# A rounded chain's products side by side: one 256-column matmul for two of 128

## The chip, the cores and the metric

The kernel runs on one core of one Trainium2 chip. The metric is the time of the program on the device in microseconds. Three runs of the kernel before gave 594.59, 587.58 and 593.89; their median is 593.89 us.

## What is computed

x has shape (2, 1024, 128). Three layers are added to it in turn: half a mixture-of-experts feed-forward layer, a "test-time training" attention layer, and the feed-forward layer again. The change lies in the middle one:

```python
x = x + 0.5 * ffn(layernorm(x)); x = x + attn(layernorm(x)); x = x + 0.5 * ffn(layernorm(x))

def attn(x):
    k, v = split(x @ W_KV)                        # swapped so that the 1024 positions come first
    def _mlp(params, h):
        W1, b1, W2, b2 = params
        return silu(h @ W1 + b1) @ W2 + b2
    def loss_fn(params, k_t, v_t):
        return mean((_mlp(params, k_t) - v_t) ** 2)
    def step(params, kvt):                        # one step of gradient descent, LR = 1e-3
        g = grad(loss_fn)(params, *kvt)
        return tuple(p - LR * gp for p, gp in zip(params, g)), None
    params, _ = lax.scan(step, (W1, b1, W2, b2), (k, v))     # 1024 steps, each on 2 rows
    return _mlp(params, x @ W_Q)
```

The scan has 1024 steps in sequence, each of them on two rows of k and v with the weights that the step before left.

## The kernel before, in words

The scan is cut into 16 blocks of 64 steps, 128 rows each. Within a block all rows go through the network at once with the weights at the block's start, and what earlier rows of the same block would have changed in the weights is added as masked products: the hidden layer gets `ed[1]` times k k, the output gets `ed[0]` times a a, the error's way back gets e e times a's rows. One such pass over a block is a step (not one of the reference's). A block is settled by several of them, each with the errors of the pass before it.

A step belongs to a chain (class `Chain`), a set of tiles, semaphores and four PSUM banks. The **rounded chain** `ahead` (banks 0 to 3: `h_bank`, `y_bank`, `d_bank`, `t_bank`) works in float32r, a rounded float32 that TensorE takes in one pass, where float32 takes two; it runs three passes on the next block with old weights. The chains `mid` (rounded) and `final` (float32) work on banks 4 to 7 and make the present block's three passes; `mid` makes the first. After the third the weights are moved.

A step on the engines:

- TensorE, `pe_h`: hidden layer, k times w1 plus `ed[1]` times kk. ScalarE, `act_silu`: a = silu, th = tanh.
- TensorE, `pe_y`: `ed[0]` times aa, w2 times a (the output product), then the transposes of a and of th into `t_bank`, and the product a a into `h_bank`.
- ScalarE, `act_rows`: copies the transposed a to `rows`. VectorE, `dve_e`: e (output minus v), then `aa` (a a out of `h_bank`, masked), then `u` (from `rows` and the transposed th).
- GpSimd, `pool_slope`: slope from u and rows.
- TensorE, `pe_da`: ee times rows, plus w2t times e, into `d_bank`. `pe_products`: e e into `y_bank`, the transpose of e into `t_bank`; ScalarE, `act_erows`, copies that to `ed[0]`.
- VectorE, `dve_d`: d = `ed[1]` from slope and `d_bank`. `dve_ee`: e e out of `y_bank`, masked.

`final` and `mid` have the same, without a a and e e in the last round.

The order on each engine is written out by hand; engines wait for each other by semaphores named after what is done (`rows_done`, `aa_mm`, `da_done`, ...). The first four passes of the rounded chain (`first_steps`) are interleaved with the products that make k and v. Then come 16 turns, one for each block, of three rounds: round r has the present block's pass r (late: `mid` for r = 0, `final` for 1 and 2) and the rounded chain's pass r on the next block (early), the last turn only the late ones. VectorE's order in a round is: `dve_e` late, `dve_e` early, `dve_d` and `dve_ee` late, `dve_d` and `dve_ee` early; after three rounds `update_params` moves the weights of `final`, `mid` and `ahead` in a run of small instructions (line 1406). In a chain's bank different engines are kept apart by waits: ScalarE copies rows before VectorE reads the transposed th of the same bank.

In the trace every product made by `mm` has line 1117. Tiles are known by name: `ahead_a` alone is a a, `ahead_e` alone e e, `ahead_a,ahead_w` the output product, `rounded,ahead_ed` the second term of the hidden layer, `mid_ed` and `last_ed` the `ed` of the other two chains; `sq` holds all th, u and slope and what `final` has for a and e; `stage` holds k, v and others, `rounded` the rounded k and kk. Lines: the transposes 1011 (a), 1013 (th), 1032 (e); silu 1063, tanh 1064; rows 1069; e 1086, aa 1090, u 1093; d 1100, ee 1107; slope 1112.

Of the kernel before, what the change touches and what calls it, by code (L numbers as in the profile page):

```python
# [15 lines left out]
P = 128  # L16
# [38 lines left out]
class Chain:  # L55
# [6 lines left out]
    k: Any  # L62
    kk: Any
    a: Any
    th: Any
    rows: Any
    e: Any
# [45 lines left out]
def mk_macaron(nc, x, wq, wkv, w1, b1, w2, w2t, b2, router, experts, out):  # L113
# [20 lines left out]
    with ExitStack() as ctx:  # L134
        def sb(name, shape, dt=F32):
            return ctx.enter_context(nc.sbuf_tensor(name, shape, dt))
# [4 lines left out]
        def sem(name):  # L141
# [87 lines left out]
        y_rows = stage[:, NT * ROW:NT * ROW + TOPK * T].rearrange("p (k n) -> p k n", k=TOPK)  # L229
        q_out = stage[:, 4 * T:4 * T + 2 * COLS].rearrange("p (b n) -> p b n", n=COLS)  # L230
        ahead_ed = sb("ahead_ed", [P, 3, 2, P], F32R)
        ahead_a, ahead_e, ahead_w1, ahead_w2 = (
            sb(n, [P, P], F32R) for n in ("ahead_a", "ahead_e", "ahead_w1", "ahead_w2"))
        ahead_aa, ahead_ee = (sb(n, [P, 3, P], F32R) for n in ("ahead_aa", "ahead_ee"))
        ahead_w2t = sb("ahead_w2t", [P, P], F32R)
        ahead_rows = sb("ahead_rows", [P, P + 2], F32R)
        ahead_th, ahead_u, ahead_slope, last_a, last_e, last_th, last_u, last_slope = (
            sq[:, n // FJ, n % FJ * P:(n % FJ + 1) * P] for n in range(8))
# [119 lines left out]
        def chain_sems(name):  # L358
# [9 lines left out]
        ahead = Chain(bank[0], bank[1], bank[2], bank[3], k_r, kk_r, ahead_a[:], ahead_th[:], ahead_rows, ahead_e[:],  # L368
                      ahead_ed, ahead_aa, ahead_ee, ahead_u[:], ahead_slope[:], ahead_w1[:], ahead_w2[:],
                      ahead_w2t[:], ahead_b1[:], ahead_b1_half[:], ahead_b2[:], **chain_sems("ahead"))  # L370
        final = Chain(bank[4], bank[5], bank[6], bank[7], k_t, kk, last_a[:], last_th[:], last_rows, last_e[:],
                      last_ed, last_aa, last_ee, last_u[:], last_slope[:], w1_sb[:], w2_sb[:],
                      w2t_sb[:], b1_sb[:], b1_half[:], b2_sb[:], **chain_sems("final"))

# [562 lines left out]
        def turn_steps(turn):  # L937
# [7 lines left out]
                early.append(Step(ahead, n + r, n + r, turn + 1, r, early[-1] if r else None))  # L945
            return late, early if turn < NBLK - 1 else []

        def as_kind(step, ap):

            return ap.bitcast(F32) if step.chain is final and step.old.chain is not final else ap  # L950
# [35 lines left out]
        def pe_y(pe, step, turn):  # L986
            x, old = step.chain, step.old
            fresh = is_fresh(step)
            if step.m:
                pe.wait_ge(x.ee_done, step.m)  # L990
            if old is not None:
                if turn > 0 and x is not ahead:
                    pe.wait_ge(params_done, params_at(turn, "b1"))
                pe.wait_ge(old.chain.erows_done, old.n + 1)
                if fresh:
                    pe.wait_ge(old.chain.aa_done, old.m + 1)
                mm(x.y_bank, as_kind(step, old.chain.ed[:, old.to, 0, :]), as_kind(step, old.chain.aa[:, old.to, :]),
                   stop=False)
            pe.wait_ge(x.a_done, step.n + 1)
            if fresh:  # L1000
                pe.wait_ge(params_done, params_for(step, turn, "w2"))
            elif old.chain is mid and turn:
                pe.wait_ge(params_done, params_at(turn, "w2"))
            mm(x.y_bank, x.w2, x.a, start=old is None).then_inc(x.y_done, 1)
            if fresh:
                pe.wait_ge(params_done, params_for(step, turn, "w2t"))
            elif old.chain is mid and turn:
                pe.wait_ge(params_done, params_at(turn, "w2t"))
            if step.n:
                pe.wait_ge(x.erows_done, step.n)  # L1010
            nc.tensor.transpose(x.t_bank[:, 0:P], x.a.bitcast(F32), ident[:])  # L1011
            pe.wait_ge(x.th_done, step.n + 1)
            nc.tensor.transpose(x.t_bank[:, P:2 * P], x.th, ident[:]).then_inc(x.t_done, 1)  # L1013
# [12 lines left out]
        def pe_products(pe, step):  # L1026
            x = step.chain
            if step.products:
                mm(x.y_bank, x.e, x.e).then_inc(x.ee_mm, 1)
            pe.wait_ge(x.rows_done, step.n + 1)  # L1030
            pe.wait_ge(x.u_done, step.n + 1)
            nc.tensor.transpose(x.t_bank[:, 2 * P:3 * P], x.e.bitcast(F32), ident[:]).then_inc(x.et_done, 1)

        def bias_bank(x):

            return x.y_bank if x is final else x.d_bank
# [34 lines left out]
        def act_erows(act, step, turn):  # L1071
            x = step.chain
            act.wait_ge(x.et_done, step.n + 1)
            if x is final and turn:
                if step.to == ROUNDS - 2:
                    act.wait_ge(gap_made, turn)
                elif step.to == ROUNDS - 1:
                    act.wait_ge(new_squared, turn + 1)
            nc.scalar.copy(x.ed[:, step.to, 0, :], x.t_bank[:, 2 * P:3 * P]).then_inc(x.erows_done, 1)

        def dve_e(dve, step, turn):
            x = step.chain
            dve.wait_ge(x.y_done, step.n + 1)
            if is_fresh(step) and (x is ahead or turn):
                dve.wait_ge(params_done, params_at(turn, "ahead_b2" if x is ahead else "b2"))
            nc.vector.scalar_tensor_tensor(x.e, x.y_bank[:, 0:P], x.b2, v_t[:, col(step.block)], ALU.add,  # L1086
                                           ALU.subtract).then_inc(x.e_done, 1)
            if step.products:
                dve.wait_ge(x.aa_mm, step.m + 1)
                nc.vector.scalar_tensor_tensor(x.aa[:, step.to, :], x.h_bank[:, 0:P], 1.0, mask, ALU.add,  # L1090
                                               ALU.mult).then_inc(x.aa_done, 1)
            dve.wait_ge(x.rows_done, step.n + 1)
            nc.vector.scalar_tensor_tensor(x.u, x.rows[:, 0:P].bitcast(F32), 1.0, x.t_bank[:, P:2 * P], ALU.subtract,  # L1093
                                           ALU.mult).then_inc(x.u_done, 1)

        def dve_d(dve, step):
# [285 lines left out]
        def _(dve):  # L1382
# [8 lines left out]
                    nc.vector.tensor_tensor(w, w, sums, ALU.subtract).then_inc(signal, 1)  # L1391

            def start_params():
                nc.vector.tensor_scalar(b1_half[:], b1_sb[:], 0.5, None, ALU.mult).then_inc(params_done, 1)
                nc.vector.tensor_copy(ahead_w1[:], w1_sb[:]).then_inc(params_done, 1)
                nc.vector.tensor_scalar(ahead_b1_half[:], b1_sb[:], 0.5, None, ALU.mult).then_inc(params_done, 1)
                nc.vector.tensor_copy(ahead_b1[:], b1_sb[:]).then_inc(params_done, 1)
                nc.vector.tensor_copy(ahead_w2[:], w2_sb[:]).then_inc(params_done, 1)
                nc.vector.tensor_copy(ahead_b2[:], b2_sb[:]).then_inc(params_done, 1)
                nc.vector.tensor_copy(ahead_w2t[:], w2t_sb[:]).then_inc(params_done, 1)  # L1400
# [7 lines left out]
            def update_params(turn, more):  # L1408
# [17 lines left out]
                if more:  # L1426
                    dve.wait_ge(ahead_upd1, turn + 2)
                    if turn >= 0:
                        dve.wait_ge(params_done, params_at(turn + 1, "w2t"))
                    moved_by(a.w1, a.d_bank[:, 0:P], 0.5 * GRAD, f.w1)  # L1430
                    moved_by(a.b1_half, a.d_bank[:, P:P + 1], 0.25 * GRAD, f.b1_half)
                    moved_by(a.b1, a.d_bank[:, P:P + 1], 0.5 * GRAD, f.b1)
# [353 lines left out]
```

## Time and profile before

| | |
|---|---|
| median of three runs | 593.89 us (587.58 to 594.59) |
| the profiled execution | 592.42 us, span 590.7 us, mean granted clock 0.909 |
| TensorE busy, its weight loads | 489.1 us (83%), 403.3 us (68%) |
| VectorE, ScalarE, GpSimd busy | 331.5 us (56%), 256.3 us (43%), 245.7 us (42%) |
| DMA over the span | mean 52 GB/s |

The profile was taken from one execution. Busy time counts an engine's instructions from start to end; those of TensorE overlap, and their ends are modelled. The scan runs from about 193 to 399 us; ahead of it and behind it stand the two feed-forward layers. In the scan nearly nothing is moved by DMA. A row of the timeline has start, duration, engine, line, operation and tiles (written <- read), the shape and how many neighbours were merged into it; in brackets the idle time before it and what ended it.

### The profile page before, as it was taken

What the parts mean: (1) busy time and instruction counts of PE and PEld (TensorE: products, weight loads), DVE (VectorE), ACT (ScalarE), POOL (GpSimd) and SP (SyncE); (2) the same over time, 40 slices, a digit from 0 to 9 for tenths busy, and PEclk for the clock granted to TensorE, in tenths of its full rate; (3) what the DMA queues carried; (4) which work ended last, traced back from release to release, by engine and by line L of the source; (5) the groups of instructions that cost most, each with busy time, mean ns of one, the idle gap of its engine ahead of it and who ended that gap; (6) DMA issues with size and microseconds to landing.
All of it is one profiled execution on the core that took longest, in us unless ns stands there. A gap on an engine that the chain in (4) does not pass through costs nothing.

```text
span 590.7 us, 10911 instructions
## 1 busy us (share of the span) xinstructions
PE 489.1 (83%) x3251; PEld 403.3 (68%) x3251; DVE 331.5 (56%) x1249; ACT 256.3 (43%) x693; POOL 245.7 (42%) x366
## 2 busy tenths in 40 slices
PE   8794399999919989999999999988975279999970
PEld 6451159999904778888888888873732047999960
DVE  4941145555438568877787778754762035555533
ACT  3540145555510555555555555545622034545530
POOL 3277404454510325455545554552057701444440
PEclk8876599999978999999999999999779579999995
DMA  9953420100058100000000000000013150101008
GB/s 197 258 199 95 112 55 29 36 31 30 21 147 156 21 0 2 1 2 1 2 2 1 2 1 2 2 2 2 2 36 90 54 140 11 35 28 35 26 19 213
DMA packets 41207, 30.96 MB, mean 52 GB/s; under 512 B 3870, under 2 KB 36773, under 8 KB 41152
## 3 DMA queue, kind: packets, MB, share of 16 engines
q1 hardware_dynamic: 31296, 19.17, 13.9%
q0 software_dynamic: 4544, 8.47, 4.3%
q10 hardware_dynamic: 5312, 2.62, 1.7%
q8 instruction: 30, 0.49, 0.3%
q14 instruction: 25, 0.20, 0.1%
HBM read 15.55 MB, written 15.61 MB: 53 GB/s over the span
## 4 chain that ended last, share of the span: by engine, by line
PE 63%; DVE 12%; ACT 7%; issue 6%; another core or an unknown queue 5%; DMA 3%; POOL 3%; DVEq 1%; ACTq 0%; POOLq 0%
PE bank L1117 13%; PE bank L692 12%; PE bank L679 11%; PE bank L650 6%; PE bank L553 4%; DMA stage<-y_dram 3%; PE bank L1011 2%; ACT ahead_a L1063 2%; PE bank L641 2%; PE bank L572 1%; POOL sq L1112 1%; PE bank L667 1%; ACT sq L1064 1%; PE bank L642 1%
## 5 line engine op out<-in xcount | busy, mean ns | idle before, releaser
L1466 DVE TENSOR_TENSOR sq<-bank,relu 128x512 f32<-128x512 f32 x110 | 76.0, 691 | 147.4 <-ACT relu L783 110.5
L1238 POOL DMA_INDIRECT y_dram<-y_out,stage x78 | 75.7, 970 | 124.8 <-ACT y_out L800 121.7
L783 ACT ACTIVATE relu<-bank 128x512 f32<-128x512 f32 x110 | 65.7, 597 | 128.5 <-remote 49.4
L1233 POOL DMA_INDIRECT slots_dram<-rows,slots x64 | 62.8, 982 | 69.2 <-DVE slots L491 50.3
L692 PE MATMUL bank<-proj_w,sq 128*128 x624 | 86.3, 281 | 3.8 <-DVE sq L1466 3.7
L679 PE MATMUL bank<-tileT,tile_w 128*128 128x128 f32 x624 | 82.1, 275 | 0.0
L692 PEld LDWEIGHTS bank<-proj_w,sq 128*128 128x128 f32 x624 | 75.7, 191 | 7.6 <-issue 4.9
L679 PEld LDWEIGHTS bank<-tileT,tile_w 128*128 128x128 f32 x624 | 75.9, 192 | 1.0 <-issue 1.0
L650 PE MATMUL bank<-sq,proj_w 128*128 128x512 f32 x64 | 42.3, 747 | 33.8 <-issue 17.4
L553 PE MATMUL bank<-ones 128*128 128x512 f32 x60 | 36.3, 756 | 15.2 <-DVE res L1501 12.7
L800 ACT ACTIVATE y_out<-bank,stage 128x128 f32<-128x128 f32 x78 | 28.6, 367 | 34.7 <-PE bank L692 30.8
L650 PEld LDWEIGHTS bank<-sq,proj_w 128*128 128x128 f32 x64 | 12.2, 224 | 44.0 <-issue 22.0
L641 PE MATMUL bank<-rounded,shared_parts 128*128 128x512 f32 x32 | 26.6, 830 | 10.5 <-DVE rounded L1456 6.8
L553 PEld LDWEIGHTS bank<-ones 128*128 128x128 f32 x60 | 13.5, 240 | 29.2 <-issue 13.8
L1478 DVE COPY tile_w<-fc_w 128x512 f32 x78 | 32.5, 417 | 0.0
L1112 POOL TENSOR_TENSOR sq<-sq,ahead_rows 128x128 f32<-128x128 f32 x49 | 22.3, 454 | 16.9 <-DVE sq L1093 16.8
L1112 POOL TENSOR_TENSOR sq<-sq,last_rows 128x128 f32<-128x128 f32 x32 | 14.6, 457 | 32.0 <-DVE sq L1093 32.0
L1013 PE MATMUL bank<-ident,sq 128*128 128x128 f32 x97 | 26.8, 276 | 0.0
L1112 POOL TENSOR_TENSOR sq<-sq,mid_rows 128x128 f32<-128x128 f32 x16 | 7.4, 461 | 46.5 <-DVE sq L1093 46.5
L1086 DVE SCALAR_TENSOR_TENSOR sq<-bank,b_sb,stage 128x128 f32<-128x128 f32 x32 | 11.2, 351 | 22.7 <-PE bank L1117 22.7
L641 PEld LDWEIGHTS bank<-rounded,shared_parts 128*128 128x128 f32 x32 | 7.6, 238 | 21.2 <-issue 12.6
L1100 DVE SCALAR_TENSOR_TENSOR ahead_ed<-sq,bank 128x128 fp32r<-128x128 f32 x49 | 14.1, 287 | 13.5 <-POOL sq L1112 12.7
(282 smaller groups left out, 1235.5 us busy)
## 6 DMA issues: line engine op xcount, KB each, us to landing
slots_dram<-pad SPq DMA_DIRECT2D x2, 2535.0 KB, 16.5
stage<-slots_dram SPq DMA_DIRECT2D x18, 260.0 KB, 5.0
fc_w<-experts SPq DMA_DIRECT2D x1, 2048.0 KB, 14.3
proj_w<-experts SPq DMA_DIRECT2D x1, 2048.0 KB
stage<-y_dram SPq DMA_DIRECT2D x8, 256.0 KB, 5.5
stage<-y_dram ACTq DMA_DIRECT2D x8, 256.0 KB, 6.2
y_dram<-y_out,stage POOLq DMA_INDIRECT x78, 2.2
res<-x SPq DMA_DIRECT2D x4, 256.0 KB, 4.1
```

The costliest lines, as they stand in the source:

```text
L553: nc.tensor.matmul(bank[0][:], ones[:], ones[:].unsqueeze(1).to_broadcast([P, 4, P]), start=True, stop=True)
L641: nc.tensor.matmul(wide, w_hi, lnT_hi[:, cols], start=True, stop=False)
L650: nc.tensor.matmul(bank[4 + g % 2][:], proj_w[:, 0, j * P:(j + 1) * P], sq[:, i % 2, :], start=j == 0, stop=j == FJ - 1).then_inc(proj_don ...
L679: last = nc.tensor.matmul(bank[i % 2][:, f_cols], tile_w[:, i % 2, f_cols], tileT[:, (f * NQ + tile_q(i)) % 2, tile_cols(i)], start=True, ...
L692: last = nc.tensor.matmul(bank[4 + i % 2][:, 0:P], sq[:, i % 2, f_cols], proj_w[:, k, f_cols], start=j == 0, stop=j == FJ - 1)
L783: nc.scalar.activation(relu[:, i % 2, :], bank[i % 2][:], ACT.Relu).then_inc(relu_done, 1)
L1112: nc.gpsimd.tensor_tensor(x.slope, x.u, x.rows[:, 0:P].bitcast(F32), ALU.subtract).then_inc(x.slope_done, 1)
L1117: return nc.tensor.matmul(out_bank[:, 0:P], lhs_t, rhs, start=start, stop=stop)
L1233: nc.gpsimd.indirect_dma_start(to, bass.IndirectOffsetOnAxis(slots[:, n:n + 1], 0), rows[:, k, b, :], None, bounds_check=limit, oob_is_err ...
L1238: nc.gpsimd.indirect_dma_start(y_dram.ap(), bass.IndirectOffsetOnAxis(tiles[:, t, P:P + 1].bitcast(U32), 0), y_out[:, t % YBUFS, :], None, ...
L1466: nc.vector.tensor_tensor(sq[:, i % 2, :], bank[i % 2][:], relu[:, i % 2, :], ALU.mult)\
L1478: nc.vector.tensor_copy(tile_w[:, t % 2, :].rearrange("p (a c) -> p a c", a=1), fc_w[:, experts[stored_as(t)], :]).then_inc(tile_w_copied, 1)
```

## The change

In the rounded chain alone (`merged` is set), a and three other tiles now lie side by side in `ahead_moving`: w2t, e, a rounded identity, a. Two instructions take two neighbours at once as their moving operand: `x.a` against [identity, a] gives the transpose of a and a a, both into `t_bank`; `x.e` against [w2t, e] gives the error's product and e e, both into `d_bank`. The separate products a a and e e are dropped, and so are their semaphores: VectorE's aa waits for `rows_done`, its ee for `da_done`. The transposed th comes behind the merged product, at the third place of `t_bank`, the transposed e at the fourth. In `pe_da` the error's product comes first and the accumulated term (`ee` times `rows`) second. The sums for w1 and b1 go to `y_bank`. VectorE makes the rounded identity once, in `start_params`. The chains `mid` and `final` keep their instructions.

```diff
-        ahead_a, ahead_e, ahead_w1, ahead_w2 = (
-            sb(n, [P, P], F32R) for n in ("ahead_a", "ahead_e", "ahead_w1", "ahead_w2"))
+        ahead_w1, ahead_w2 = (sb(n, [P, P], F32R) for n in ("ahead_w1", "ahead_w2"))
...
-        ahead_w2t = sb("ahead_w2t", [P, P], F32R)
+        ahead_moving = sb("ahead_moving", [P, 4, P], F32R)
+        ahead_w2t, ahead_e, ident_r, ahead_a = (ahead_moving[:, n, :] for n in range(4))
...
+        def part(x, what):
+            at = {"aT": (x.t_bank, 0), "thT": (x.t_bank, 2 if x.merged else 1), "aa": (x.t_bank, 1) if x.merged
+                  else (x.h_bank, 0), "da": (x.d_bank, 0), "ee": (x.d_bank, 1) if x.merged else (x.y_bank, 0),
+                  "eT": (x.t_bank, 3 if x.merged else 2)}
+            into, n = at[what]
+            return into[:, n * P:(n + 1) * P]
+
+        def sums_bank(x):
+            return x.y_bank if x.merged else x.d_bank
...
+            if x.merged:
+                if step.n:
+                    pe.wait_ge(x.erows_done, step.n)
+                nc.tensor.matmul(x.t_bank[:, 0:2 * P], x.a, x.merged[:, 2:4, :], start=True, stop=True)
+                pe.wait_ge(x.th_done, step.n + 1)
+                nc.tensor.transpose(part(x, "thT"), x.th, ident[:]).then_inc(x.t_done, 1)
+                return
...
         def pe_da(pe, step):
             x, old = step.chain, step.old
+            if x.merged:
+                if step.n:
+                    pe.wait_ge(x.d_done, step.n)
+                    pe.wait_ge(x.ee_done, step.m)
+                pe.wait_ge(x.e_done, step.n + 1)
+                done = nc.tensor.matmul(x.d_bank[:, 0:2 * P], x.e, x.merged[:, 0:2, :], start=True,
+                                        stop=old is None)
+                if old is not None:
+                    pe.wait_ge(x.rows_done, step.n + 1)
+                    done = mm(x.d_bank, x.ee[:, old.to, :], x.rows[:, 0:P], start=False)
+                done.then_inc(x.da_done, 1)
+                return
...
-            if step.products:
+            if step.products and not x.merged:
                 mm(x.y_bank, x.e, x.e).then_inc(x.ee_mm, 1)
...
-            weights = mm(x.d_bank, k_rows[:, step.block, :], d_now.bitcast(F32))
+            weights = mm(sums_bank(x), k_rows[:, step.block, :], d_now.bitcast(F32))
...
             if step.products:
-                dve.wait_ge(x.aa_mm, step.m + 1)
-                nc.vector.scalar_tensor_tensor(x.aa[:, step.to, :], x.h_bank[:, 0:P], 1.0, mask, ALU.add,
+                if x.merged:
+                    dve.wait_ge(x.rows_done, step.n + 1)
+                else:
+                    dve.wait_ge(x.aa_mm, step.m + 1)
+                nc.vector.scalar_tensor_tensor(x.aa[:, step.to, :], part(x, "aa"), 1.0, mask, ALU.add,
                                                ALU.mult).then_inc(x.aa_done, 1)
             dve.wait_ge(x.rows_done, step.n + 1)
...
-                dve.wait_ge(x.ee_mm, step.m + 1)
-                nc.vector.tensor_tensor(x.ee[:, step.to, :], x.y_bank[:, 0:P], mask, ALU.mult).then_inc(x.ee_done, 1)
+                if x.merged:
+                    dve.wait_ge(x.da_done, step.n + 1)
+                else:
+                    dve.wait_ge(x.ee_mm, step.m + 1)
+                nc.vector.tensor_tensor(x.ee[:, step.to, :], part(x, "ee"), mask, ALU.mult).then_inc(x.ee_done, 1)
...
             def start_params():
+                nc.vector.tensor_copy(ident_r, ident[:])
```

## Rows read from the trace of the kernel before

**Rows 1.** Stretches: length, busy us (count) by engine, granted clock, DMA share, GB/s

```profile
240.00:300.00 60.00, 57.07 (x450) 52.53 (x449) 46.62 (x218) 33.01 (x125) 31.08 (x57) 1.00 0.01 2
...
430.00:460.00 30.00, 17.14 (x46) 8.93 (x44) 11.85 (x28) 6.20 (x11) 21.32 (x22) 0.81 0.22 67
```

**Rows 2.** Chain of waits, one turn: start, us, what

```profile
259.89 0.21 DVE w2t_sb L1406
...
269.96 0.29 DVE ahead_ed L1100
...
271.63 0.21 DVE w2t_sb L1406
```

**Rows 3.** Timeline, round 0 of one turn: start, us, what

```profile
261.44 0.30 PE L1117 MATMUL bank<-ahead_a,ahead_w 128*128 128x128 f32 x1 [0.50 <-ACT ahead_a L1063]
...
261.71 0.27 PE L1013 MATMUL bank<-ident,sq 128*128 128x128 f32 x1
...
261.78 0.35 DVE L1086 SCALAR_TENSOR_TENSOR ahead_e<-bank,ahead_b,stage 128x128 fp32r<-128x128 f32 x1
...
262.02 0.27 ACT L1069 CAST ahead_rows<-bank 128x128 fp32r<-128x128 f32 x1 [0.42 <-PE bank L1013]
...
262.08 0.29 DVE L1090 SCALAR_TENSOR_TENSOR ahead_aa<-bank,nmask 128x128 fp32r<-128x128 f32 x1
...
262.32 0.29 DVE L1093 SCALAR_TENSOR_TENSOR sq<-ahead_rows,bank 128x128 f32<-128x128 f32 x1
...
262.52 0.28 DVE L1100 SCALAR_TENSOR_TENSOR mid_ed<-sq,bank 128x128 fp32r<-128x128 f32 x1
...
262.69 0.46 POOL L1112 TENSOR_TENSOR sq<-sq,ahead_rows 128x128 f32<-128x128 f32 x1 [0.41 <-DVE sq L1093]
...
262.86 0.30 PEld L1117 LDWEIGHTS bank<-stage,mid_ed 128*128 128x128 f32 x2 [0.20 <-DVE mid_ed L1100]
...
263.24 0.29 DVE L1100 SCALAR_TENSOR_TENSOR ahead_ed<-sq,bank 128x128 fp32r<-128x128 f32 x1 [0.24 <-POOL sq L1112]
```

**Rows 4.** Timeline, round 1 of the same turn

```profile
265.00 0.27 PE L1013 MATMUL bank<-ident,sq 128*128 128x128 f32 x1
...
265.02 0.31 PE L1117 MATMUL bank<-ahead_a 128*128 128x128 f32 x1
...
265.17 0.44 PE L1117 MATMUL bank<-last_rows,mid_ee 128*128 128x128 f32 x2
265.29 0.34 DVE L1086 SCALAR_TENSOR_TENSOR ahead_e<-bank,ahead_b,stage 128x128 fp32r<-128x128 f32 x1
265.31 0.27 ACT L1069 CAST ahead_rows<-bank 128x128 fp32r<-128x128 f32 x1 [0.38 <-PE bank L1013]
...
265.44 0.39 PE L1117 MATMUL bank<-w2t_sb,sq 128*128 128x128 f32 x2
...
265.55 0.28 DVE L1090 SCALAR_TENSOR_TENSOR ahead_aa<-bank,nmask 128x128 fp32r<-128x128 f32 x1
...
265.75 0.27 DVE L1093 SCALAR_TENSOR_TENSOR sq<-ahead_rows,bank 128x128 f32<-128x128 f32 x1
...
266.66 0.29 DVE L1100 SCALAR_TENSOR_TENSOR ahead_ed<-sq,bank 128x128 fp32r<-128x128 f32 x1 [0.16 <-POOL sq L1112]
```

**Rows 5.** Timeline of TensorE, rounded products of 512 columns at either clock

```profile
31.63 0.63 PE L642 MATMUL bank<-rounded,shared_parts 128*128 128x512 f32 x1
32.05 0.63 PE L643 MATMUL bank<-rounded,shared_parts 128*128 128x512 f32 x1
...
42.18 0.40 PE L642 MATMUL bank<-rounded,shared_parts 128*128 128x512 f32 x1
42.41 0.40 PE L643 MATMUL bank<-rounded,shared_parts 128*128 128x512 f32 x1
```

**Rows 6.** Timeline, round 2 of the same turn

```profile
268.58 0.35 DVE L1086 SCALAR_TENSOR_TENSOR ahead_e<-bank,ahead_b,stage 128x128 fp32r<-128x128 f32 x1
268.61 0.27 ACT L1069 CAST ahead_rows<-bank 128x128 fp32r<-128x128 f32 x1 [0.26 <-PE bank L1013]
```

More of the change, by code:

```diff
@@ L64 @@
     a: Any
+    merged: Any
     th: Any
@@ L366, in mk_macaron @@
         slope_u, slope_rows = last_u, last_slope
-        ahead = Chain(bank[0], bank[1], bank[2], bank[3], k_r, kk_r, ahead_a[:], ahead_th[:], ahead_rows, ahead_e[:],
+        ahead = Chain(bank[0], bank[1], bank[2], bank[3], k_r, kk_r, ahead_a, ahead_moving, ahead_th[:], ahead_rows, ahead_e,
                       ahead_ed, ahead_aa, ahead_ee, ahead_u[:], ahead_slope[:], ahead_w1[:], ahead_w2[:],
-                      ahead_w2t[:], ahead_b1[:], ahead_b1_half[:], ahead_b2[:], **chain_sems("ahead"))
-        final = Chain(bank[4], bank[5], bank[6], bank[7], k_t, kk, last_a[:], last_th[:], last_rows, last_e[:],
+                      ahead_w2t, ahead_b1[:], ahead_b1_half[:], ahead_b2[:], **chain_sems("ahead"))
+        final = Chain(bank[4], bank[5], bank[6], bank[7], k_t, kk, last_a[:], None, last_th[:], last_rows, last_e[:],
                       last_ed, last_aa, last_ee, last_u[:], last_slope[:], w1_sb[:], w2_sb[:],
@@ L1008, in pe_y @@
                 pe.wait_ge(params_done, params_at(turn, "w2t"))
+            if x.merged:
[5 more added lines that the diff above has]
+                return
             if step.n:
                 pe.wait_ge(x.erows_done, step.n)
-            nc.tensor.transpose(x.t_bank[:, 0:P], x.a.bitcast(F32), ident[:])
+            nc.tensor.transpose(part(x, "aT"), x.a.bitcast(F32), ident[:])
             pe.wait_ge(x.th_done, step.n + 1)
-            nc.tensor.transpose(x.t_bank[:, P:2 * P], x.th, ident[:]).then_inc(x.t_done, 1)
+            nc.tensor.transpose(part(x, "thT"), x.th, ident[:]).then_inc(x.t_done, 1)
             if step.products:
@@ L1031, in pe_products @@
             pe.wait_ge(x.u_done, step.n + 1)
-            nc.tensor.transpose(x.t_bank[:, 2 * P:3 * P], x.e.bitcast(F32), ident[:]).then_inc(x.et_done, 1)
+            nc.tensor.transpose(part(x, "eT"), x.e.bitcast(F32), ident[:]).then_inc(x.et_done, 1)
         def bias_bank(x):
-            return x.y_bank if x is final else x.d_bank
+            return x.y_bank
         def pe_update1(pe, step, done):
@@ L1078, in act_erows @@
                     act.wait_ge(new_squared, turn + 1)
-            nc.scalar.copy(x.ed[:, step.to, 0, :], x.t_bank[:, 2 * P:3 * P]).then_inc(x.erows_done, 1)
+            nc.scalar.copy(x.ed[:, step.to, 0, :], part(x, "eT")).then_inc(x.erows_done, 1)
         def dve_e(dve, step, turn):
@@ L1088, in dve_e @@
             if step.products:
-                dve.wait_ge(x.aa_mm, step.m + 1)
-                nc.vector.scalar_tensor_tensor(x.aa[:, step.to, :], x.h_bank[:, 0:P], 1.0, mask, ALU.add,
+                if x.merged:
[3 more added lines that the diff above has]
+                nc.vector.scalar_tensor_tensor(x.aa[:, step.to, :], part(x, "aa"), 1.0, mask, ALU.add,
                                                ALU.mult).then_inc(x.aa_done, 1)
             dve.wait_ge(x.rows_done, step.n + 1)
-            nc.vector.scalar_tensor_tensor(x.u, x.rows[:, 0:P].bitcast(F32), 1.0, x.t_bank[:, P:2 * P], ALU.subtract,
+            nc.vector.scalar_tensor_tensor(x.u, x.rows[:, 0:P].bitcast(F32), 1.0, part(x, "thT"), ALU.subtract,
                                            ALU.mult).then_inc(x.u_done, 1)
@@ L1399, in start_params @@
                 nc.vector.tensor_copy(ahead_b2[:], b2_sb[:]).then_inc(params_done, 1)
-                nc.vector.tensor_copy(ahead_w2t[:], w2t_sb[:]).then_inc(params_done, 1)
+                nc.vector.tensor_copy(ahead_w2t, w2t_sb[:]).then_inc(params_done, 1)
                 for rounded_w, w in ((mid_w1, w1_sb), (mid_w2, w2_sb), (mid_w2t, w2t_sb)):
@@ L1429, in update_params @@
                         dve.wait_ge(params_done, params_at(turn + 1, "w2t"))
-                    moved_by(a.w1, a.d_bank[:, 0:P], 0.5 * GRAD, f.w1)
-                    moved_by(a.b1_half, a.d_bank[:, P:P + 1], 0.25 * GRAD, f.b1_half)
-                    moved_by(a.b1, a.d_bank[:, P:P + 1], 0.5 * GRAD, f.b1)
+                    moved_by(a.w1, sums_bank(a)[:, 0:P], 0.5 * GRAD, f.w1)
+                    moved_by(a.b1_half, sums_bank(a)[:, P:P + 1], 0.25 * GRAD, f.b1_half)
+                    moved_by(a.b1, sums_bank(a)[:, P:P + 1], 0.5 * GRAD, f.b1)
                     dve.wait_ge(ahead_upd2, turn + 2)
```

## The prediction

> **What bounds the kernel now.** I read four views: busy time by stretch, the chain of waits in order of time, the timeline of one turn with all engines, and the ends of TensorE's records in it. The change touches only the scan, about 193 to 399 us. In its middle TensorE is busy 57.07 of 60 us, its weight loads 52.53, and the granted clock is 1.00, the 2.4 GHz level [rows 1]. That looks like a TensorE limit. The chain says otherwise. A turn repeats every 11.74 us: VectorE's copy of w2t ends one at 259.89 and the next at 271.63, and the last step before that closing run of parameter updates is VectorE's ahead_ed at 269.96 [rows 2]. So the turn's length is that of a loop through all engines: a product on TensorE, the activation on ScalarE, TensorE's transposes, ScalarE's copy ahead_rows, VectorE's u, GpSimd's slope, VectorE's d, and the next product.
>
> In round 0 of a turn the reader can follow it [rows 3]. The rounded chain's output product ends at 261.74 (261.44 + 0.30), the second transpose at 261.98. ScalarE's copy of a's rows runs 262.02 to 262.29. VectorE starts e at 261.78, the evicted a a (aa) at 262.08, **while ScalarE is still copying**, and u at 262.32, 0.03 after the copy. Directly behind u, 0.20 later, stands d of the other chain (mid_ed, 262.52), and TensorE waits for that: its weight load for stage,mid_ed shows 0.20 idle until DVE mid_ed. GpSimd's slope at 262.69 and ahead_ed at 263.24 (waiting for POOL) follow from the same u. TensorE is full, but its stalls sit behind VectorE's order.
>
> **The change, part by part.** *TensorE's instructions.* Per step of the rounded chain two 128-column instructions go (aa, e e), and two grow to 256 columns. A 128-column pass costs 0.11: f32 products of two passes each end 0.22 apart (265.61 to 265.83) [rows 4]. No row has a rounded product of 256 columns. Nearest from above in width: 512 rounded columns end 0.23 apart at 2.4 GHz (42.58 to 42.81) [rows 5], so 256 take about 0.12, as one f32 pass does. The other bound is two passes, as f32 takes for 128 columns: 0.23. I take 0.11 to 0.12, since the 512-column rows are of the same type. The place of aa and the transpose: a product whose columns take 0.11 ends 0.16 behind a rounded 128-column product (aa ends 265.33; the two f32 passes behind it end 265.61, so the first ends 265.50) [rows 4]. Behind the output product the merged one therefore ends at +0.16, and the second transpose at +0.27, where rows now show +0.24 (261.74 to 261.98) [rows 3]. What stood behind is gained: aa ended 0.06 after the transpose and the next two passes 0.28 after that; now they end 0.22 after the transpose. Net 0.03 lost, 0.12 won: 0.09. By the same arithmetic the error's product with e e wins 0.09. So 0.18 a step, 3 x 15 + 4 = 49 steps, 8.8 us **if** TensorE's stream set the time.
>
> *The moved copy of aa.* In merged form aa lies in the bank from which ScalarE copies a's rows, and VectorE's aa waits for rows_done, not for its product. Behind it in VectorE's order are u, then d and ee of the mid or final chain, then the rounded chain's d; u feeds GpSimd's slope, d of both chains TensorE's next products.
> Round 0 [rows 3]: the copy ends 0.03 later, 262.32; aa starts 0.03 after it, 262.35 instead of 262.08; u 0.20 behind it (the pitch of aa to u in round 1, 265.55 to 265.75 [rows 4]), 262.55 instead of 262.32: **0.23 late**. mid_ed follows at 262.75; TensorE already waited for it, so what it gains on its own stream (up to 0.18) is lost there, and all of 0.23 passes on. So it does to slope (262.92), ahead_ed (263.47) and the product behind it.
> Round 1 [rows 4], counted from that: the copy ended 265.58, plus 0.03 and 0.03 is 265.64, where aa stands at 265.55: **0.08** more, through u and slope to ahead_ed (266.66, which waits for POOL). e at 265.29 is no help, it starts behind last_u.
> Round 2 [rows 6]: e starts 268.58, aa can follow it by 0.26 (265.29 to 265.55 in round 1), at 268.84, and the copy ends 268.88. If both slip alike, aa waits up to 0.09 more. But e stands behind the final chain's u and slips by the whole 0.31, while the copy follows the rounded chain's own activation, which ScalarE takes after the final chain's: that comes from d of the final chain, which in round 1 waited for GpSimd as long as for u and slips hardly more than 0.23. I take **0** more, and keep 0.09 as the bound.
> Per turn 0.31, times 15 turns with a rounded chain: **+4.6 us**. The turn's end is a run of VectorE updates behind ahead_ed and ee, so nothing there gives it back.
>
> *The rest.* e e's copy waits for the d bank's product, which d before it already awaited: 0. The error's product is now issued ahead of the accumulated term, which ends it about 0.06 later behind e; e ends at 265.63 and d, at 266.66, waits for POOL [rows 4], so that is hidden; without that cover it would be 3 x 0.06 a turn, 2.7 us. Weight sums go to another bank: 0. One more copy of the identity on VectorE, 0.2 us, runs while results are still loading: 0. The four first steps stand between the key products: from 0.7 us gained (4 x 0.18) to 0.2 lost; I take 0.3 gained. No DMA is moved.
>
> Sum: 592.42 (the profiled execution) + 4.6 - 0.3 = **596.7, say 597**. That execution is 1.5 under the median shown and inside its spread (587.58 to 594.59), so I leave the sum on it. Bounds: with the first round's wait alone and the first steps' gain 592.4 + 3.4 - 0.7 = 595; with 0.09 in round 2 and none gained 598.5.
>
> **The rivals.** *TensorE's stream sets the time.* For it: the 57.07 of 60 us. Against it: stalls that end on VectorE or GpSimd in each round [rows 3, 4]. Its time: 592.4 - 8.8 = **584**. The Trainium skill (Perfetto Trace Analysis, Identifying the Most-Contended Engine) says to take the engine with the highest occupancy as the one to improve, and weight-load busy share for TensorE; by that rule this rival holds. The Trainium skill (TensorE: Matmul & The Clock Gate, Back-to-back issue gap) gives 81 ns for a product of 128 columns with its weight load and 131 for 512; by it a step would gain an estimated 0.13 instead of 0.18 and this rival end near 586, while the rows here have 0.11 a pass. Chance 0.14.
>
> *The wide product takes two passes.* Then the second transpose ends at +0.38, and the copy, aa and u slip another 0.11 in each round: 0.31 + 0.33 = 0.64 a turn, 9.6 us, **602**. Against it are the 512-column rows. Chance 0.10.
>
> *The clock falls, over 2% slower.* With two instructions fewer per step and longer waits TensorE could drop to 1.2 GHz inside the scan. Price: 512 columns end 0.42 apart there (32.26 to 32.68) against 0.23 [rows 5], so a pass costs about 0.22; about 82 passes a turn (450 records in 60 us [rows 1] are 88 a turn, less 6) make 18 us against 12: 6 us a turn. One turn gives 603, two **609**; it decides from the second turn on. For it: in 430 to 460 us, with TensorE busy 17.14 of 30, the clock is 0.81 [rows 1]. Against: the scan's middle has 1.00 throughout [rows 1]. Chance 0.05.
>
> *The wait is covered.* The copy of aa slips but something behind it is late anyway, and nothing moves: 590 to 593. Against it, the 0.20 idle at mid_ed. Chance 0.11.
>
> **How the numbers follow.** The forecast, 595 to 599, has 0.60. The range leaves out the TensorE rival (0.14) and the clock's second turn (0.05): 588 to 604, which holds the covered case and the two-pass case with the spread of the runs shown. Within 2% (11.9 us, about what a measurement of this kernel can tell from no change) lie all cases but the clock's second turn: slower 0.07, that and a little for several slips at once; faster 0.03, since even 584 is only 1.4% down; same 0.90.
>
> **What would show it.** After: 49 x 2 TensorE records fewer; in round 0 ahead_aa starting 0.03 after ahead_rows ends, mid_ed about 1.0 us after the output product's end instead of 0.78, and a longer idle before stage,mid_ed; a turn of 12.05 us. Wrong would be: a turn below 11.7 (TensorE bound), the second transpose later than +0.3 (two passes), u no later than now (covered), or a granted clock under 1.00 between 212 and 390 us.

## The result and the profile after

The changed kernel takes **598.29 us** (median of 34 runs, 593.1 to 607.46) beside 592.88 us for the kernel before (34 runs, 584.69 to 597.13). The ratio is **1.011**, with an interval of 1.0085 to 1.0137: about 6.6 us slower, less than 2%, but well outside the uncertainty. Ratios leave out disturbed executions and medians don't, which is why the median of one experiment below, e4 with 604.96 us, stands far above its ratio, which rests on three of its six runs. The profiled execution took 595.69 us with a span of 593.9; TensorE's records went from 3251 to 3153, the 98 that were forecast.

The stretches of the scan answer to [rows 1]; the columns are the same (TensorE, its weight loads, VectorE, ScalarE, GpSimd).

```profile
240.00:300.00 60.00, 55.66 (x401) 49.76 (x400) 44.18 (x209) 31.50 (x117) 29.52 (x54) 0.98 0.01 1
300.00:360.00 60.00, 55.54 (x410) 49.75 (x410) 45.27 (x213) 31.99 (x120) 30.18 (x55) 1.00 0.01 2
```

In 60 us of the scan TensorE now has 44 to 49 instructions fewer and is busy 55.5 us instead of 57. Its weight loads are busy 49.8 instead of 52.5. It works less, yet every other engine is less busy too: the same stretch holds fewer turns. The chain of waits gives the turn, as in [rows 2] (start, us, what):

```profile
298.69 0.21 DVE w2t_sb L1446
...
309.12 0.29 DVE ahead_ed L1136
...
310.79 0.21 DVE w2t_sb L1446
```

It is 310.79 - 298.69 = 12.10 us, where it was 11.74. Round 0 of the next turn, in the timeline, answers to [rows 3]:

```profile
312.33 0.30 PE L1156 MATMUL bank<-ahead_moving,ahead_w 128*128 128x128 f32 x1 [0.50 <-ACT ahead_moving L1096]
...
312.47 0.35 PE L1026 MATMUL bank<-ahead_moving 128*128 128x256 f32 x1
...
312.66 0.27 PE L1028 MATMUL bank<-ident,sq 128*128 128x128 f32 x1
...
312.67 0.35 DVE L1119 SCALAR_TENSOR_TENSOR ahead_moving<-bank,ahead_b,stage 128x128 fp32r<-128x128 f32 x1
...
312.96 0.27 ACT L1102 CAST ahead_rows<-bank 128x128 fp32r<-128x128 f32 x1 [0.47 <-PE bank L1028]
...
313.26 0.29 DVE L1126 SCALAR_TENSOR_TENSOR ahead_aa<-bank,nmask 128x128 fp32r<-128x128 f32 x1 [0.24 <-ACT ahead_rows L1102]
...
313.47 0.28 DVE L1129 SCALAR_TENSOR_TENSOR sq<-ahead_rows,bank 128x128 f32<-128x128 f32 x1
313.67 0.28 DVE L1136 SCALAR_TENSOR_TENSOR mid_ed<-sq,bank 128x128 fp32r<-128x128 f32 x1
...
314.00 0.30 PEld L1156 LDWEIGHTS bank<-stage,mid_ed 128*128 128x128 f32 x2 [0.44 <-DVE mid_ed L1136]
```

Read it from the output product, which ends at 312.63 (312.33 + 0.30). The wide product ends at 312.82 and the second transpose at 312.93. ScalarE's copy ends at 313.23, and aa starts 0.03 behind it, with VectorE idle for 0.24 until ACT ahead_rows. In [rows 3] it started 0.21 ahead of that copy's end. So u starts 0.84 behind the output product (before: 262.32 - 261.74 = 0.58) and mid_ed 1.04 (0.78). TensorE's weight load for stage,mid_ed has 0.44 of idle time in front of it, where [rows 3] has 0.20. That is the mechanism in one row. TensorE's weight load ahead of it ends at 313.56 (314.00 - 0.44), 0.93 behind the output product, where it was 0.92: TensorE comes to this place no earlier, d comes later.

Its waits add up in the view of weight loads over 300 to 360 us (engine, line, releaser: us in total, times, longest). First the kernel before:

```profile
PEld bank L1117 <- DVE mid_ed L1100: 1.0, 5, 0.2
```

And the changed one:

```profile
PEld bank L1156 <- DVE mid_ed L1136: 2.1, 5, 0.4
PEld bank L1156 <- DVE ahead_ed L1136: 2.1, 10, 0.2
```

The line for mid_ed has doubled. The line for ahead_ed, the rounded chain's own d in rounds 0 and 1, must be read with care, since the views list idle time only from 0.15 on. Before, TensorE stood idle there too, for 0.12 in round 0 and 0.04 in round 1 (medians over the turns). And e3 below, which merges only e e and has the turn of before, shows such a line as well:

```profile
PEld bank L1145 <- DVE ahead_ed L1125: 1.1, 5, 0.2
```

There TensorE comes earlier and d doesn't come later. What is late in the changed kernel shows at the start of ahead_ed: 1.76 behind the output product in round 0 and 1.74 in round 1, where it was 1.51 and 1.64. In round 1 of the turn shown:

```profile
317.90 0.29 DVE L1136 SCALAR_TENSOR_TENSOR ahead_ed<-sq,bank 128x128 fp32r<-128x128 f32 x1 [0.24 <-POOL sq L1151]
...
318.24 0.19 PEld L1156 LDWEIGHTS bank<-rounded,ahead_ed 128*128 128x128 f32 x1 [0.21 <-DVE ahead_ed L1136]
```

To see in which round the time went, I measured the spacing of VectorE's e of the other chain (mid in round 0, final in rounds 1 and 2), which takes part in every round. These are medians of the start times over the turns of one trace, in us; the last column is their sum.

| kernel | round 0 to 1 | 1 to 2 | 2 to 0 | turn |
|---|---|---|---|---|
| before | 3.45 | 3.42 | 4.86 | 11.73 |
| changed | 3.70 | 3.52 | 4.88 | 12.10 |
| difference | +0.245 | +0.104 | +0.015 | +0.364 |

Over 15 turns that is 0.364 x 15 = 5.5 us.

### The profile page after: what moved, and what is told of

It is laid out like the page before. It is cut to its first block, busy times and chain, and to the rows that moved or that the text cites. A ratio compares the mean times of both kernels' runs of the same rounds, so it can differ in the third digit from the quotient of the medians.

```text
span 593.9 us, 10731 instructions
## 1 busy us (share of the span) xinstructions
PE 489.3 (82%) x3153; PEld 397.3 (67%) x3153; DVE 330.1 (56%) x1250; ACT 257.6 (43%) x693; POOL 246.3 (41%) x366
## 4 chain that ended last, share of the span: by engine, by line
PE 53%; DVE 18%; issue 9%; ACT 7%; POOL 5%; another core or an unknown queue 4%; DMA 3%; ACTq 0%; DVEq 0%; POOLq 0%
PE bank L693 12%; PE bank L680 11%; PE bank L1156 8%; PE bank L651 6%; POOL sq L1151 4%; PE bank L554 3%; DMA stage<-y_dram 2%; DVE sq L1129 2%; DVE ahead_ed L1136 1%; PE bank L668 1%; ACT sq L1097 1%; PE bank L644 1%; PE bank L642 1%; PE bank L643 1%
## 5 line engine op out<-in xcount | busy, mean ns | idle before, releaser
L651 PE MATMUL bank<-sq,proj_w 128*128 128x512 f32 x64 | 44.6, 786 | 27.9 <-issue 15.8
L554 PE MATMUL bank<-ones 128*128 128x512 f32 x60 | 32.3, 684 | 15.1 <-DVE res L1541 12.5
L1096 ACT ACTIVATE sq<-bank,b_sb 128x128 f32<-128x128 f32 x32 | 11.8, 368 | 22.4 <-PE bank L1156 22.4
```

The costliest lines, as they stand in the source:

```text
L554: nc.tensor.matmul(bank[0][:], ones[:], ones[:].unsqueeze(1).to_broadcast([P, 4, P]), start=True, stop=True)
L651: nc.tensor.matmul(bank[4 + g % 2][:], proj_w[:, 0, j * P:(j + 1) * P], sq[:, i % 2, :], start=j == 0, stop=j == FJ - 1).then_inc(proj_don ...
```

## The experiments

Each ran beside the kernel before (medians 591.9 to 592.9). A turn is the sum of the three spacings, as in the table above.

**e1: the wait alone.** The kernel before, with one wait more ahead of aa; no TensorE instruction differs.

```
 if step.products:
     dve.wait_ge(x.aa_mm, step.m + 1)
+    if x is ahead:
+        dve.wait_ge(x.rows_done, step.n + 1)
     nc.vector.scalar_tensor_tensor(x.aa[:, step.to, :], x.h_bank[:, 0:P], ...
```

> The kernel before, with one wait more: the rounded chain's aa on VectorE also waits until ScalarE has copied a's rows. TensorE's instructions are those of before. Theory (the wait on rows holds back u and d in VectorE's order): in round 0 aa starts 0.03 us after the copy ends, u about 0.78 us after the output product's end instead of 0.58, mid_ed about 0.98 instead of 0.78; a turn of 11.95 to 12.05 us instead of 11.73; ratio to before 1.005 to 1.009. Rival (the 256-column product is what costs, by ending the transposes later): a turn stays at 11.73, ratio 1.000. Rival (the new order in the error's product costs): the same, 1.000.

Measured: 599.52 us, ratio 1.014 (1.010 to 1.018), turn 12.01. Two lines on VectorE, with all of TensorE's old products, make the kernel as slow as the change does. The turn is where the theory had it (11.95 to 12.05); the ratio is above its 1.005 to 1.009, since 15 turns with 0.28 more (below) make 4.2 us and the ratio 8.4. The section after the experiments takes that up under the sum. The rows of round 0 are those of the changed kernel:

```profile
310.57 0.27 ACT L1069 CAST ahead_rows<-bank 128x128 fp32r<-128x128 f32 x1 [0.42 <-PE bank L1013]
...
310.87 0.29 DVE L1092 SCALAR_TENSOR_TENSOR ahead_aa<-bank,nmask 128x128 fp32r<-128x128 f32 x1 [0.19 <-ACT ahead_rows L1069]
...
311.07 0.28 DVE L1095 SCALAR_TENSOR_TENSOR sq<-ahead_rows,bank 128x128 f32<-128x128 f32 x1
...
311.60 0.30 PEld L1119 LDWEIGHTS bank<-stage,mid_ed 128*128 128x128 f32 x2 [0.40 <-DVE mid_ed L1102]
```

By rounds it costs +0.195, +0.07 and +0.02, together +0.28 of the 0.364.

**e2: the width alone.** The rounded chain's transpose of a is 256 columns wide (its second half is not read), while aa keeps its own product, its own bank and its old wait; e e is not merged.

```
+if x.merged:
 ...
+    nc.tensor.matmul(x.t_bank[:, 0:2 * P], x.a, x.merged[:, 2:4, :], start=True, stop=True)
+    pe.wait_ge(x.th_done, step.n + 1)
+    nc.tensor.transpose(part(x, "thT"), x.th, ident[:]).then_inc(x.t_done, 1)
+    mm(x.h_bank, x.a, x.a).then_inc(x.aa_mm, 1)
+    return
```

> Only the a part of the change, and aa nevertheless from a product of its own in its own bank, with the wait of before: the 256-column product and the later second transpose stay, the wait on rows goes, TensorE issues as many instructions as before. Theory (the wait): only the copy's end slips, by about 0.05 us; round 0 passes that on through u, rounds 1 and 2 do not: a turn of 11.75 to 11.85, ratio 1.000 to 1.003. Rival (the width costs): a turn of 12.1, ratio 1.010.

Measured: 596.32 us, ratio 1.008 (1.005 to 1.0105), turn 11.82. The wider product costs 0.05, 0.01 and 0.03 by rounds, together +0.08 a turn, as the theory had it. Two passes would have cost 0.11 and more in each round. Over 15 turns 0.08 makes 1.2 us; the ratio says some 4.6, above the theory's 1.000 to 1.003. That execution's scan is 2.3 us longer than before's, so half of the ratio is not in the scan of these traces; what the runs show of it stands under the sum. With e1, the parts add to 0.28 + 0.08 = 0.36 a turn, the whole of the change; by rounds they don't add, as round 1 is 0.03 short of the change and round 2 as much over it.

**e3: only the error's product merged with e e**, and **e4: only a's transpose merged with a a.** Each is the changed kernel with the other half put back as it was.

```
e3:  "thT": (x.t_bank, 1), "aa": (x.h_bank, 0), "ee": (x.d_bank, 1) if x.merged else (x.y_bank, 0)
     -if x.merged: ... matmul(x.t_bank[:, 0:2 * P], x.a, ...)        # in pe_y
e4:  "aa": (x.t_bank, 1) if x.merged else (x.h_bank, 0), "ee": (x.y_bank, 0)
     -if x.merged: ... matmul(x.d_bank[:, 0:2 * P], x.e, ...)        # in pe_da
```

> Only the e part of the change: one 256-column product for w2t e and e e, aa and a's transpose as before. Theory (the wait on rows): nothing on the loop changes, TensorE's 0.09 us a step falls into stalls; a turn of 11.70 to 11.75, ratio 0.998 to 1.001. Rival (TensorE's stream sets the time): 0.27 a turn less, a turn near 11.5, ratio 0.993. Rival (the order in the error's product costs): a turn over 11.8, ratio above 1.003.

> Only the a part of the change, with the wait on rows; the error's product and e e as before. Theory (the wait): the whole cost is here, a turn of 12.05 to 12.12, ratio 1.008 to 1.013. Rival (the e part costs): a turn of 11.75, ratio 1.000.

Measured: e3 592.58 us, ratio 1.0007 (0.998 to 1.004), turn 11.75. e4 has ratio 1.012 (1.006 to 1.018), and its turn, where the clock stays at 2.4 GHz, is 12.10. So in the turn the merge of e e is free and worth nothing, and the merge of a a is the whole loss. e3 also answers the question whether TensorE's stream sets the time. Its row for 300 to 360 us:

```profile
300.00:360.00 60.00, 56.77 (x438) 51.51 (x438) 46.98 (x222) 32.48 (x122) 30.91 (x57) 1.00 0.00 1
```

It has 438 TensorE instructions where the kernel before has 454 in the same stretch, and the turn is the same.

**e5 to e7: aa later in VectorE's order.** If aa holds back what stands behind it, it may go to the end. The rounded chain's aa moves behind u, d and ee: in the changed kernel (e5, where the transpose of e must then wait for aa, since both use one bank), in the kernel before (e6), and with only e e merged (e7).

```
-if step.products:
+if step.products and x is not ahead:        # in dve_e
 ...
+def dve_aa(dve, step): ...                  # called behind dve_d of the other chain
+pe.wait_ge(x.aa_done, step.m + 1)           # e5 only, ahead of the transpose of e
```

> The changed kernel with one thing moved on VectorE: the rounded chain's aa comes behind u and behind d and ee of the other chain (TensorE's transpose of e then also waits for aa, which lies in the same bank). All of TensorE's merged products stay. Theory (aa, waiting for rows, holds back what stands behind it on VectorE): u at 0.63 us after the output product's end in all rounds (0.84, 0.82, 0.83 in the changed kernel), mid_ed at about 0.84 instead of 1.04; a turn of 11.6 to 11.85 instead of 12.10; ratio to before 0.995 to 1.003. Rival (the wide product itself is what costs): a turn stays at 12.0 to 12.1, ratio near 1.01.

> The kernel before with the same move on VectorE: the rounded chain's aa behind u and behind d and ee of the other chain; nothing else. Theory (u on VectorE is on the loop that sets a turn): round 0 unchanged, since u waits for rows there; in rounds 1 and 2 u 0.12 to 0.15 us earlier; a turn of 11.5 to 11.7 instead of 11.73, ratio 0.993 to 0.999. Rival (ScalarE's or TensorE's order takes the gain back): a turn of 11.73, ratio 1.000.

> The e part of the change (one product for w2t e and e e), aa from its own product as before, and aa moved on VectorE as in the run beside it. Theory: the same turn as with the move alone, 11.5 to 11.7, or a little less where TensorE ends a stall; ratio 0.992 to 0.999. Rival (the move gains nothing): 11.75, ratio 1.000.

Measured: e5 600.05 us, ratio 1.012 (1.006 to 1.019), turn 12.09; e6 591.42, 0.998 (0.994 to 1.002), 11.71; e7 591.85, 1.0004 (0.9965 to 1.004), 11.70. In e6 and e7 the theory missed: neither turn is clearly below that of before, and no ratio can be told from 1, as the rival had it. **e5 is a miss in the total, not in the mechanism.** Rounds 0 and 1 came back to 3.51 and 3.41. Round 2 went from 4.88 to 5.17, because its aa now stands so late that TensorE waits for it in front of the transpose of e, and the update's products stand behind that:

```profile
307.13 0.28 DVE L1137 SCALAR_TENSOR_TENSOR ahead_aa<-bank,nmask 128x128 fp32r<-128x128 f32 x1
...
307.56 0.30 PE L1067 MATMUL bank<-ident,ahead_moving 128*128 128x128 f32 x1 [0.45 <-DVE ahead_aa L1137]
```

**e8: one product put back.** The changed kernel with one more product of 128 columns per step that nothing reads, to see whether the drop of the clock (below) goes.

```
+nc.tensor.matmul(x.h_bank[:, P:2 * P], x.a, x.a, start=True, stop=True)
```

> The changed kernel with one more TensorE product a step that nothing reads (a a into an unused part of the hidden layer's bank), so that TensorE issues as many 128-column weight loads in the a part as before. It asks for the part of the time that turns do not explain: in the changed kernel's trace the clock fell to 1.2 GHz once in the scan (a turn of 13.19 instead of 12.10). Theory (TensorE's thinner stream lets the clock fall there): turns of 12.10 to 12.15, no stretch at 1.2 GHz between 212 and 392 us, ratio 1.008 to 1.010 and a highest run under 601. Rival (the falls come with the longer stalls or by chance): 1.2 GHz stretches in the scan again, runs up to 605, ratio 1.011 or more.

Measured: 597.62 us, ratio 1.012 (1.006 to 1.018), turn 12.10. An instruction more per step on TensorE costs nothing. One turn of 13.10 is still there, so the theory missed and the rival stands.

**e9: the changed kernel with u first.** TensorE's instructions and banks stay; as in e5 the transpose of e also waits for aa. u goes ahead of aa; in round 0 aa follows behind d and ee of the other chain, in rounds 1 and 2 directly behind u.

```
+if r:
+    dve_aa(dve, early[r])        # behind u
 ...                              # d and ee of the other chain
+if r == 0:
+    dve_aa(dve, early[r])
 ...
+pe.wait_ge(x.aa_done, step.m + 1)           # ahead of the transpose of e
```

> The changed kernel with VectorE's order alone altered: the rounded chain's u goes ahead of its aa; in round 0 aa then stands behind d and ee of the other chain, in rounds 1 and 2 directly behind u. TensorE's instructions, the banks and the wait of aa for the copy of a's rows stay those of the changed kernel; the transpose of e also waits for aa. Theory (aa waits for the copy and holds back u and d behind it): u starts at the copy's end, 0.03 behind it, so u is back at 0.63 behind the output product in round 0 (now 0.84) and 0.61 in rounds 1 and 2 (now 0.82); the rounds take 3.34, 3.29 and 5.15 us, the turn 11.75 to 11.80 instead of 12.10, and the ratio to the kernel before is 0.998 to 1.006. Rival (the 256-column products, or the place of the merged e e, cost it somewhere else on the way): u comes early but the turn stays at 12.0 or more and the ratio at 1.009 to 1.013. Second rival (as in the run with aa late in the changed kernel): TensorE's transpose of e in rounds 1 and 2 waits for aa, now one instruction later than u, and holds the updates' products: round 2 at 5.25 or more, turn 11.9, ratio 1.006 or more.

Measured: 595.89 us beside 592.87, ratio **1.002 (0.998 to 1.006)**, turn 11.80. Round 0, to be read beside the rows of the changed kernel:

```profile
300.23 0.30 PE L1164 MATMUL bank<-ahead_moving,ahead_w 128*128 128x128 f32 x1 [0.50 <-ACT ahead_moving L1098]
...
300.86 0.27 ACT L1104 CAST ahead_rows<-bank 128x128 fp32r<-128x128 f32 x1 [0.47 <-PE bank L1028]
...
301.15 0.29 DVE L1131 SCALAR_TENSOR_TENSOR sq<-ahead_rows,bank 128x128 f32<-128x128 f32 x1 [0.24 <-ACT ahead_rows L1104]
...
301.36 0.28 DVE L1144 SCALAR_TENSOR_TENSOR mid_ed<-sq,bank 128x128 fp32r<-128x128 f32 x1
...
301.69 0.30 PEld L1164 LDWEIGHTS bank<-stage,mid_ed 128*128 128x128 f32 x2 [0.24 <-DVE mid_ed L1144]
301.69 0.49 PE L1164 MATMUL bank<-stage,mid_ed 128*128 128x128 f32 x2
301.76 0.28 DVE L1137 SCALAR_TENSOR_TENSOR ahead_aa<-bank,nmask 128x128 fp32r<-128x128 f32 x1
```

Now u takes the place directly behind the copy, mid_ed is at +0.83 and TensorE's idle time is 0.24. The place of aa in VectorE's order gives back 0.30 of the 0.364 a turn. The 0.07 that stays agrees with the width alone (e2, 0.08). That the turn came out where it was forecast is partly luck: the rounds took 3.50, 3.40 and 4.89 where 3.34, 3.29 and 5.15 were expected, and the errors cancel.

**e10: the kernel before with more of its aa moved.** As e6, and in round 1 the final chain's aa goes behind the rounded chain's u.

```
+if late[r].products and r:
+    dve_aa(dve, late[r])         # behind early's u
```

> The kernel before, with VectorE's order alone altered: the rounded chain's aa goes behind u and d of the other chain (as in the run that moved it alone: 11.71 us a turn, ratio 0.998), and the final chain's aa in round 1 goes behind the rounded chain's u. Theory (VectorE's order ahead of u and d sets the round, so that what stands ahead of them costs its pitch): round 1 shortens by 0.10 to 0.15, the turn to 11.55 to 11.65, ratio 0.990 to 0.997. Rival (u is no longer what ends last, the slope, ScalarE's order or TensorE's own stream take it back, as rounds 0 and 1 did with the rounded chain's aa alone): the turn stays at 11.70 and the ratio within 0.003 of 1.

Measured: 592.44 us, ratio 1.0003 (0.998 to 1.003), turn 11.72: the theory's 11.55 to 11.65 is missed. In round 1:

```profile
276.32 0.29 DVE L1093 SCALAR_TENSOR_TENSOR sq<-ahead_rows,bank 128x128 f32<-128x128 f32 x1
...
276.53 0.28 DVE L1099 SCALAR_TENSOR_TENSOR last_aa<-bank,nmask 128x128 f32<-128x128 f32 x1
...
276.73 0.28 DVE L1106 SCALAR_TENSOR_TENSOR last_ed<-sq,bank 128x128 f32<-128x128 f32 x1
```

The rounded chain's u came 0.15 earlier (0.58 behind the output product instead of 0.73), but the moved aa now stands between u and d of the final chain, and that d stayed where it was (0.98 instead of 0.99). The rounded chain's own d came 0.06 earlier, and the round is 0.02 shorter (3.40 instead of 3.42): in the kernel before TensorE's idle time in front of that d is only 0.04 in this round, so most of an advance finds TensorE still at the load ahead of it. A delay there is paid, an advance hardly is.

## Why the prediction was right, and where it was off

**What bounds the turn: right.** The loop through VectorE's order sets it, not TensorE's share. e1 shows it from one side (no TensorE instruction changed, slower by as much), e9 from the other (TensorE as in the change, the time nearly that of before), e3 and e7 from the third (an instruction less per step, no gain). The Trainium skill (Perfetto Trace Analysis, Identifying the Most-Contended Engine) would have the engine with the highest occupancy improved first, with TensorE judged by its weight loads. TensorE is that engine, with weight loads busy for 52.5 of 60 us; e3 gave it 49 instructions fewer, and the ratio is 1.0007. Read as giving that engine less to do, the rule is not borne out in this scan.

**Round 0: the step was right, its size a little short.** Forecast 0.23, that is 0.20 for the wait and 0.03 for the width; measured 0.245, with 0.195 for the wait alone (e1) and 0.05 for the width alone (e2). The term that was mis-sized is the width: the second transpose ends 0.30 behind the output product in the row above (312.93 - 312.63), where 0.27 was forecast and [rows 3] have 0.24. The wide product itself ends 0.19 behind the output product instead of 0.16 (0.17 in rounds 1 and 2; the forecast's own rows give 265.50 - 265.33 = 0.17, not 0.16). So it takes one pass, but a little longer one than the 0.11 to 0.12 that I took from the 512-column rows [rows 5].

**Round 1: right in place, 0.08 forecast, 0.104 measured.** The forecast had 0.05 for the wait and 0.03 for the width; alone they measured 0.07 (e1) and 0.01 (e2), and together 0.03 more than that. u shows why: it starts 0.73 behind the output product before and with the width alone, 0.78 with the wait alone, and 0.82 with both. Only when aa waits for the copy does the copy's later end reach u. (The forecast's own rows give 265.64 - 265.55 = 0.09, not 0.08.) The path named (u, slope, ahead_ed) is the one that shows: ahead_ed starts 0.10 later, TensorE's load for it follows 0.05 behind its end as before (318.24, 267.00), and the final chain's products queue behind it. From the final chain's d to its next e it is 1.93 us (317.18 to 319.11); before it was 1.86 (266.01 to 267.87). The other 0.03 came ahead of that d, which stands behind u on VectorE; I had taken it to wait for GpSimd and hardly to slip.

**Round 2: 0 forecast, 0.015 measured.** The bound of 0.09 wasn't needed: e stands behind the final chain's u and slipped with it, as argued, while the rounded chain's output product slipped less: it ends 0.37 behind that e instead of 0.45.

**The sum.** Per turn 0.31 was forecast and 0.364 measured; the gap of 0.05 is 0.015, 0.024 and 0.015 by rounds. Times 15 it is 5.5 us instead of 4.6. The first steps' gain of 0.3 is there: from ScalarE's first silu of the rounded chain to the first e of `mid` it is 19.84 us before (193.68 to 213.52) and 19.52 after (193.60 to 213.12). e3 has 19.66, so there, between the key products, instructions saved on TensorE do pay. Together that is 5.1 us where 4.3 were forecast. Predicted 597, measured 598.3. In the profiled executions the difference is only 3.3 us (595.69 and 592.42), since behind the scan the changed kernel's execution had 3 us less to go (188.0 from the last copy of w2t to the end, before 191.0). The predicted time was counted from that one execution and lands near the median partly for that reason; the turn is the better test.

**What the turn doesn't explain.** The ratio says 6.6 us, 1.5 more than these 5.1. As an estimate, that goes with the clock. The 36 executions listed for the changed kernel have a mean granted clock of 0.907, the 69 of the kernel before listed with the experiments 0.912. A straight line through those 69 gives 3.7 us for each 0.01 of mean clock. A single fall in the trace (below) has about the same price: 3.4 us at half clock lower the mean over 594 us by 0.003 and cost 1.1. At equal mean clock, by that line, the changed kernel is 4.6 us slower, e1 5.3, e2 2.1 and e9 0.6; turns and first steps give 5.1, 4.2, 1.2 and 0.6. The line is good to some 1.5 us (e7 comes out 2.2 faster where its turns and first steps give 0.7). By this estimate the high ratios of e1 and e2 are in large part a lower clock. Why the clock was lower in these executions is not shown.

**The rivals.** TensorE's stream (584) is refuted by e3, e7 and e8. Two passes (602) are refuted by e2 and by the transpose at +0.30, where +0.38 was given; it lies just inside the +0.3 that was named as the sign. Covered (590 to 593) is refuted by the 0.44 in front of stage,mid_ed and by the turn of 12.10.

**The clock: this step missed.** A fall of the clock inside the scan had a chance of 0.05 and a price of 6 us a turn. The clock did fall, in one turn of the changed kernel's profile. In the stretches of 2 us around it (columns as above) the third value from the end is the granted clock:

```profile
238.00:240.00 2.00, 1.79 (x10) 1.50 (x10) 1.56 (x8) 0.91 (x4) 0.60 (x2) 0.80 0.03 8
240.00:242.00 2.00, 2.00 (x10) 1.97 (x10) 0.67 (x3) 1.13 (x5) 1.61 (x3) 0.50 0.00 0
242.00:244.00 2.00, 2.00 (x18) 2.00 (x17) 1.34 (x6) 0.71 (x3) 0.43 (x1) 0.85 0.00 0
```

The clock is at 0.50, the 1.2 GHz level, for 3.4 us from 239.2 on, and that turn takes 13.19 us instead of 12.10. So the price was wrong, not only the chance: a fall of this length costs 1.1 us, not 6. A granted clock under 1.00 was also one of the four signs named for being wrong; it came, but the turn with it is no explanation of the result (1.1 us against 5.5).

The kernel before has no fall in its scan. e8 has one in such a turn, although TensorE has an instruction more per step. e4 has five of 3.4 us, each in a turn of 13.5 to 13.7, and one of 6.8 us in its first turn (14.51, where the changed kernel's took 12.55); e9 has one of 6.8 us there too. e1, with the longer waits, has none until the turn behind the last one with a rounded chain. The falls of 3.4 us in turns with a rounded chain all begin in round 0, 2.0 to 3.8 us behind the copy of w2t. TensorE's thinnest stretch stands there: it is busy 1.50 of 2.00 us from 237 to 239. But at the same place of the next two turns it is busy 1.50 as well, and no fall follows. What starts one is **open**: neither the number of instructions nor the length of the waits told them apart.

**Why aa has to wait at all.** In the merged form aa lies in the bank that ScalarE copies from. The Trainium skill (PSUM — Partial Sum Buffer, PSUM bank collisions raise a hardware error) says that two engines that access one bank in the same quadrant of its partitions at once raise an error, two reads included. The rows agree so far that none of the 49 aa overlaps the copy in the changed kernel, where 47 of 49 did before (from another bank, as in [rows 3]); what an overlap in one bank would do no run here shows.

## What to carry to other kernels

When two products are merged into one, look first at what reads the result: a copy that could run beside another engine's becomes one that waits for it, and in an engine's fixed order everything behind it waits too. The row to look for is a wait on the busiest engine that another engine's instruction ends; instructions saved in front of such a wait only make it longer. If the merge is wanted, put the instruction that carries the loop (here u) ahead of the one that now waits, and count what stands behind the late one on TensorE as well.

## What the hardware showed that I had not expected

A 256-column rounded product ends 0.19 behind a 128-column one of the same kind in round 0 (312.82 against 312.63) and 0.17 in rounds 1 and 2, and the transpose behind it another 0.11 later. So doubling the columns of such a product made the next instruction end 0.02 to 0.05 us later, not 0.11.

The granted clock can fall in the midst of a scan in which TensorE is busy over 90% of the time: from 239.2 for 3.4 us, behind two us with 1.50 busy, at 1.1 us for the turn.

A turn of three rounds with five engines can be in balance. In round 1, u 0.06 later costs 0.07 (e1), while u 0.15 earlier gives back 0.02 (e10).
